# A spectral loop with the next batch's first tile ahead of the x transform

**Trace summary.** One profiled execution on the slowest core, in us unless ns is written; L12 is line 12 of the kernel. 1 busy time (PEld: TensorE's weight loads), 2 busy tenths in 40 slices (PEclk: granted clock), 3 DMA queues, 4 the chain that ended last, 5 costly groups with the idle time before them and its releaser, 6 DMA issues.

```text
span 1640.6 us, 43496 instructions
## 1 busy us (share of the span) xinstructions
PE 1501.0 (91%) x18000; PEld 635.5 (39%) x18000; DVE 1456.7 (89%) x1533; ACT 1295.0 (79%) x1487; POOL 81.9 (5%) x91
## 2 busy tenths in 40 slices
PE   4799999999899999999999999999999999999897
PEld 2354555445443343333333433333333334333211
DVE  3577777776699998999999999989999999999998
ACT  2244544444599999899999999998999999999997
POOL 2000000000010001000100100010001001000100
PEclk9899999999999999999999999999999999999999
DMA  9999999994925762676278357636761783576034
GB/s 203 194 219 240 227 223 232 213 220 112 202 27 130 194 155 44 166 175 125 52 186 218 42 129 188 160 47 156 173 136 42 195 206 53 125 183 160 4 104 128
DMA packets 202956, 245.55 MB, mean 150 GB/s; under 512 B 129800, under 2 KB 131152, under 8 KB 202800
## 3 DMA queue, kind: packets, MB, share of 16 engines
q1 hardware_dynamic: 200064, 236.15, 63.0%
q0 software_dynamic: 2736, 7.15, 1.4%
HBM read 161.46 MB, written 81.79 MB: 148 GB/s over the span
## 4 chain that ended last, share of the span: by engine, by line
PE 52%; issue 20%; ACT 20%; DVE 3%; DMA 2%; POOL 1%; SPq 0%; POOLq 0%; DVEq 0%; ACTq 0%; PEldq 0%
PE ps L623 33%; ACT y_buf L745 18%; PE ps L493 8%; PE ps L505 7%; DMA big_h<-x 2%; PE ps L481 1%; DVE big_h L1006 1%; PE ps L453 1%; ACT g_all L686 1%; ACT big_f L691 1%; DVE big_h L847 0%; PE ps L463 0%; PE ps L532 0%; PE ps L559 0%; SPq L357 0%
## 5 line engine op out<-in xcount | busy, mean ns | idle before, releaser
L745 ACT ACTIVATE y_buf<-ps,w_sel 128x1024 f32<-128x1024 f32 x576 | 621.2, 1114 | 67.4 <-PE ps L623 67.4
L1006 DVE SCALAR_TENSOR_TENSOR big_h<-y_buf,gate,big_h 128x2048 f32<-128x2048 f32 x287 | 664.4, 2345 | 4.5 <-ACT y_buf L745 2.4
L623 PE MATMUL ps<-big_f,w_sel 64*64 64x512 f32 x4608 | 597.7, 606 | 50.6 <-ACT y_buf L745 50.6
L1006 DVE SCALAR_TENSOR_TENSOR big_h<-y_buf,big_h 128x2048 f32<-128x2048 f32 x144 | 326.8, 2287 | 8.6 <-ACT y_buf L745 5.7
L745 ACT ACTIVATE y_buf<-ps,w_cols 128x1024 f32<-128x1024 f32 x288 | 312.5, 1113 | 21.2 <-PE ps L623 20.9
L623 PE MATMUL ps<-big_f,w_sh 64*64 64x512 f32 x2304 | 301.7, 602 | 17.0 <-ACT y_buf L745 16.9
L623 PEld LDWEIGHTS ps<-big_f,w_sel 64*64 64x64 f32 x4608 | 136.0, 132 | 410.0 <-ACT y_buf L745 303.2
L847 DVE CUSTOM_DVE_ANT_0 big_h<-big_h 128x576 f32<-128x576 f32 x256 | 177.9, 754 | 40.7 <-DMA big_h<-x 35.8
L856 DVE SCALAR_TENSOR_TENSOR big_h<-big_h,alpha,ps 128x1024 f32<-128x1024 f32 x144 | 183.3, 1273 | 14.5 <-PE ps L493 14.5
L691 ACT ACTIVATE big_f<-ps,febias 128x1024 f32<-128x1024 f32 x144 | 159.5, 1107 | 17.0 <-PE ps L505 17.0
L493 PEld LDWEIGHTS ps<-c_ix,g_all 64*64 64x64 f32 x3840 | 137.5, 134 | 81.9 <-issue 75.9
(11 more groups left out here) (142 smaller groups left out, 696.9 us busy)
## 6 DMA issues: line engine op xcount, KB each, us to landing
big_h<-x SPq DMA_DIRECT2D x128, 576.0 KB, 9.9
big_h<-x SPq DMA_DIRECT2D x144, 512.0 KB, 7.6
out<-big_h SPq DMA_DIRECT2D x142, 512.0 KB, 6.0
modes_scratch<-big_f POOLq DMA_DIRECT2D x16, 256.0 KB, 6.8
big_h<-modes_scratch SPq DMA_DIRECT2D x64, 64.0 KB, 3.4
big_h<-modes_scratch SPq DMA_DIRECT2D x112, 32.0 KB, 3.4
modes_scratch<-big_f POOLq DMA_DIRECT2D x16, 128.0 KB, 7.0
w_sel<-p_experts SPq DMA_DIRECT2D x32, 32.5 KB, 1.8
```

Of the source, the lines that this page charges most:

```text
L623: i = mm(ps[to, 2 * c + q, :], w[rows, :], big_f[rows, v * PAIR + p * BANK:v * PAIR + (p + 1) * BANK], start=True, stop=True)
L745: a(y_buf[m % YBUFS][:, :, c, :], ps[:, 2 * c:2 * c + 2, :], ACT.Gelu, bias=bias).then_inc(s_gelu, 1)
L1006: stt(hv, y_buf[m % YBUFS].rearrange("p q j n -> p q (j n)"), 0.5 if i < SBLOCKS else gate[:, k:k + 1], hv, MUL, ADD)\
```

**Old kernel.**

| | before |
|---|---|
| median of 3 runs | 1640.36 us (1639.0 to 1642.15) |
| the profiled execution | 1642.26 us, span 1640.6 us |
| TensorE matmul busy | 1501.0 us (91%) |
| VectorE busy | 1456.7 us (89%) |
| ScalarE busy | 1295.0 us (79%) |
| GpSimd busy | 81.9 us (5%) |
| mean granted TensorE clock | 0.985 |

**Task.**

```python
h = _group_norm(x, gn1_w, gn1_b)
h = _afno(h, w1, b1, w2, b2) + x       # 2D FFT, 32 x 32 modes mixed by two small matrices, inverse FFT, plus input
residual = h
h = _group_norm(h, gn2_w, gn2_b)
feats = _gelu(_c1(h, fe_w, fe_b))      # 1x1 convolution
# two shared 1x1 convolutions with gelu, averaged
# a gate from the mean of feats picks 4 of 16 experts, each a 1x1 convolution with gelu
return shared + sum_of_gated_experts + residual
```

**Patch.** In a pass of the loop, tile 0 of the next batch is now handled before the x transform of the batch in hand, on TensorE and ScalarE, and every other tile stands one place sooner in their lists. The last small matmul of the chain (`shift`, which makes the bias of the later convolution) leaves the end of its pass and is issued in the next pass, behind that first tile. VectorE does its last two tiles of squares before it reads the shift's result, and counts one more on its semaphore, since the first pass now issues a shift whose result is not used (its input is set to 0 first). The last pass, which has no tiles, issues the shift of the pass before and its own. Only the order of work changes otherwise.

```diff
--- before.py
+++ after.py
@@ -520,6 +520,14 @@
                     if not tiles and q >= 3:
                         srows(0, q - 3, bank=0)
 
+                def shift(b):
+
+                    pe.wait_ge(s_nb2, OPEN + b + 1)
+                    mm(ps[:, 6, 4:5], par["fe"][:, :], st[:, 20:21], start=True, stop=True).then_inc(s_fs, 1)
+
+                if tiles:
+                    tile(0)
+                shift(b - 1)
                 pe.wait_ge(s_tt, OPEN + (b + 1) * NG)
                 pe.wait_ge(s_stw, OPEN + 2 * b)
                 alone(pe)
@@ -533,7 +541,7 @@
                                        con["bx"][:, (xc * 2 + ri) * KR:(xc * 2 + ri + 1) * KR], tt_k[:, xc, ri, k:k + 8, :],
                                        start=(xc + ri == 0), stop=(xc + ri == 2))
                 i.then_inc(s_f2, 1)
-                tile(0)
+                tile(1 if tiles else 0)
 
                 pe.wait_ge(s_xk, b + 1)
                 pe.wait_ge(s_spec, OPEN + b)
@@ -548,22 +556,22 @@
                 pe.wait_ge(s_stat, 3 * b + 1)
                 mm(ps[:, 4, 0:1], sq_dup[:, :, :].rearrange("p a c -> p (a c)"), ones[:, :], start=True, stop=True)\
                     .then_inc(s_sums, 1)
-                tile(1)
+                tile(2 if tiles else 1)
 
                 pe.wait_ge(s_stat, 3 * b + 2)
                 mm(ps[:, 6, 2:4], con["grp_top"][:, :], st[:, 0:2], start=True, stop=True).then_inc(s_sums, 1)
-                tile(2)
+                tile(3 if tiles else 2)
 
                 pe.wait_ge(s_hm, b + 1)
                 for half in range(2):
                     i = mm(ps[:, 4 + half, :], par["w1"][:, :], h_modes[:, half * BANK:(half + 1) * BANK], start=True, stop=True)
                 i.then_inc(s_w1, 1)
-                tile(3)
+                tile(4 if tiles else 3)
                 pe.wait_ge(s_o1, b + 1)
                 for half in range(2):
                     i = mm(ps[:, 6 + half, :], par["w2"][:, :], o1[:, half * BANK:(half + 1) * BANK], start=True, stop=True)
                 i.then_inc(s_w2, 1)
-                tile(4)
+                tile(5 if tiles else 4)
 
                 pe.wait_ge(s_s, b + 1)
                 alone(pe)
@@ -576,15 +584,17 @@
                         i = mm(ps[p0:p0 + MODES, 4 + n // 8, (n % 8) * C:(n % 8 + 1) * C], s_k[rows, kx, :],
                                con["eye"][rows, rows], start=True, stop=True)
                 i.then_inc(s_st, 1)
-                tile(5)
-
-                tile(6)
+                tile(6 if tiles else 5)
+
+                tile(7 if tiles else 6)
                 pe.wait_ge(s_stat, 3 * b + 3)
                 mm(ps[:, 6, 0:2], con["grp_all"][:, :], st[:, 16:18], start=True, stop=True).then_inc(s_sums, 1)
-                tile(7)
-                pe.wait_ge(s_nb2, b + 1)
-                mm(ps[:, 6, 4:5], par["fe"][:, :], st[:, 20:21], start=True, stop=True).then_inc(s_fs, 1)
-                tile(8)
+                if tiles:
+                    tile(8)
+                else:
+                    tile(7)
+                    shift(b)
+                    tile(8)
 
             for q in range(NG):
                 f1(0, q)
@@ -703,21 +713,24 @@
                     if not tiles and q >= 4:
                         features(0, q - 4, bank=2)
 
+                if tiles:
+                    tile(0)
                 act.wait_ge(s_f2, OPEN + b + 1)
                 a(xk_modes.rearrange("p k c -> p (k c)").rearrange("p (a n) -> p a n", a=2), ps[:, 4:6, :], ACT.Copy)\
                     .then_inc(s_xk, 1)
-                for q in range(4):
-                    tile(q)
-                    if q == 2:
-                        act.wait_ge(s_w1, b + 1)
-                        a(o1.rearrange("p (a n) -> p a n", a=2), ps[:, 4:6, :], ACT.Gelu, bias=col(AB1)).then_inc(s_o1, 1)
-                tile(4)
+                ahead = 1 if tiles else 0
+                for q in range(3):
+                    tile(q + ahead)
+                act.wait_ge(s_w1, b + 1)
+                a(o1.rearrange("p (a n) -> p a n", a=2), ps[:, 4:6, :], ACT.Gelu, bias=col(AB1)).then_inc(s_o1, 1)
+                for q in range(3, 5):
+                    tile(q + ahead)
                 act.wait_ge(s_st, b + 1)
                 act.wait_ge(s_mfree, b + 1)
                 by_channel = ps[:, 4:6, :].rearrange("p a (n c) -> p c (a n)", c=C)
                 a(st_modes.rearrange("p (c n) -> p c n", c=C), by_channel, ACT.Copy).then_inc(s_stw, 1)
                 a(st_signed.rearrange("p (c n) -> p c n", c=C), by_channel, ACT.Copy, scale=con["sign"][:, 0:1]).then_inc(s_stw, 1)
-                for q in range(5, 9):
+                for q in range(5 + ahead, 9):
                     tile(q)
 
             for q in range(NG):
@@ -829,6 +842,7 @@
             dve.sem_inc(s_square, OPEN)
 
             dve.sem_inc(s_spec, OPEN)
+            dve.sem_inc(s_nb2, OPEN)
             dve.sem_inc(s_h, OPEN)
             dve.sem_inc(s_add, OPEN)
 
@@ -941,12 +955,12 @@
                 if not tiles:
                     image(0, 4, bank=0)
                 link(v.tensor_copy(scale2[:, bass.ds(b, 1)], s_(26)))
-                dve.wait_ge(s_fs, b + 1)
+                tile(6)
+                tile(7)
+                dve.wait_ge(s_fs, b + 2)
                 stt(febias[:, bass.ds(b, 1)], ps[:, 6, 4:5], -1.0, col(FEB), MUL, ADD).then_inc(s_spec, 1)
                 dve.wait_ge(s_spec, OPEN + b + 1)
                 assert n_chain[0] == CHAIN, n_chain
-                tile(6)
-                tile(7)
 
             for q in range(NG):
                 squares(0, q)
@@ -962,6 +976,7 @@
                 link(v.memset(wgt[0:C, 0:1], at_mean))
                 link(v.memset(wgt[C:P, 0:1], 0.0))
             v.memset(sq_dup[:, :, :], 0.0)
+            v.memset(st[:, :], 0.0)
             for t in (alpha, febias, scale2):
                 v.memset(t[:, B:B + 1], 0.0)
             for w in ("w1", "w2"):
```

**Outcome.** New time over old: 1.0048, so close to no change.

| | before | after |
|---|---|---|
| median | 1639.17 us (8 runs) | 1646.78 us (8 runs) |
| ratio after / before | | 1.0048, 95% interval 1.0034 to 1.0062 |
| span of the profiled execution | 1640.6 us | 1647.2 us |
| TensorE matmul busy | 1501.0 us | 1497.9 us |
| mean granted clock | 0.985 | 0.984 |

The change made the kernel slower by half a per cent. The whole difference of the two spans, 6.6 us, is there when the first convolution starts: 442.55 - 435.91 = 6.64 us. Behind it the kernels run alike.

The account below looks back on a forecast made before the run. The prediction took TensorE to set the spectral loop's pace, with loads capping the gain. Shorter passes, 8.8 us, plus regained clock, 3.6 us, made 12.4 us less: 1628 us, range 1618 to 1637.

Parts of the forecast that it names:

- The new tile fills the wait of 1.35 us ahead of the x transform: End of each spectral-loop pass: a 2.17 us forward transform fills TensorE's wait for ScalarE, saving 1.25 us per pass, 8.8 in seven.
- The clock is lost in two stretches: Turn of a pass: granted clock 0.91 in two 40 us stretches costs 7.2 us; filling TensorE's idle time regains 3.6 us.
- TensorE is hardly ever kept by a load: Spectral loop: TensorE sets the pace, busy 37.55 of 40 us, and loads hardly ever keep it from work.
- the chain keeps as many tiles between its links: Chain of small matmuls in a pass: as many tiles between links as before, so no new wait on VectorE.
- VectorE's last squares no longer wait for the shift: End of a pass: these squares lose a 0.58 us wait, freeing slots for loads a little sooner.
- Loads cap the gain through their share: Spectral loop: DMA share 1.04 in the full stretch, 0.99 and 0.94 in others, leaves room for only some per cent.
- A gain in the passes reaches the end whole: Whole kernel: the 12.4 us expected from the spectral loop was taken in full off the total time, giving 1628 us.
- The strongest way to a slower kernel: Spectral loop: TensorE meets unloaded tiles, the clock drops in four or five more passes, 3.6 us each, near 1650; slower: 0.08.

**Why the prediction was wrong.**

The main cause: TensorE's tiles went one place ahead and VectorE's squares did not. A slot is loaded again only when both engines have read it, so the loads came hardly sooner, and in the loop TensorE stood 18.0 us before tiles that had not landed, where the kernel before stood 0.5 us (both from 120 to 380 us). With full loads and VectorE's squares of tiles 2 to 6 moved one place sooner as well, the new order took 1635.64 us instead of 1646.78, with 3.95 us of such waits; the same squares moved in the kernel before gave 1641.33, no gain. With half of each load left out, so that a load lands in 3.9 us instead of 10.6, the new order took 1630.18 us and the old one 1638.68; with full loads they took 1646.78 and 1639.17.

- *The new tile fills the wait of 1.35 us ahead of the x transform, and a pass gets 1.25 us shorter.* The mechanism and the size were right. The wait is gone in every pass, and where no tile was late a pass took 43.0 us against 44.25.
- *The clock is lost in two stretches, 7.2 us together, and filled idle time gives back half, 3.6 us.* The mechanism was right, the size too small, since two stretches of 40 us stood for the whole loop. Before the change only two of the seven passes took 44.2 us; the five others took 45.9 to 47.9, 14 us above that in all. Where the tiles were there, all of it came back: with the squares in step the granted clock was 1.00 from 200 to 340 us, and with half loads the new order began its last pass 14.4 us sooner than the old one, where 12.4 were forecast. In the changed kernel as it was, two waits for loads in its second pass and one in its sixth brought the lower level back: behind a wait of 4.69 us a tile took 3.79 us instead of 2.17. The Trainium skill, page "TensorE: Matmul & The Clock Gate", section "HAM oscillation — how this bites in real kernels", describes this form: TensorE waits for a transfer and begins the next work at the lower level. The trace agrees in that place: 3.79 against 2.17 us.
- *TensorE is hardly ever kept by a load, and the chain keeps as many tiles between its links, so nothing new is waited for.* This is the step that failed: waits for loads were put at nothing, and 18.0 us of them came. It counted the places of the chain and took the absence of waits before as room to move. The right question was who frees a slot last. In the kernel before, VectorE was the later reader for 23 of 52 slots; after the change for 49. Being earlier on an engine that is no longer the last reader brings no load forward; it only uses up the lead that the loads had.
- *VectorE's last squares no longer wait for the shift, which frees slots a little sooner.* No gain from it shows: with the shift and these two squares moved alone the kernel took 1641.54 us, ratio 1.0006 (0.9984 to 1.0027).
- *Loads cap the gain through their share, near 1.* The cap was not the cause. With the squares in step, transfers at a share of 1.05 fed passes of 43.0 us. The changed kernel lay under that cap where its longest waits began, at 0.78 and 0.77 in the stretches from 80 to 120 us.
- *A gain in the passes reaches the end whole.* The sum implied this, and it did not hold. From the last x transform's start to the first convolution the new order took 53.4 us, the old one 48.55. 3.4 us of it is the x transform at the lower clock, behind 1.14 and 1.42 us of idle time where the old order had three waits of 0.46, 0.42 and 1.26. The prediction did not look at the last pass, which has no tile to put in the gap. With 24 matmuls on constants put there the x transform took 7.09 us again, yet the stretch still took 53.0 us: a stop of 4.80 us without a releaser had come to lie inside the 128 matmul records that transpose the modes. That the place of this stop costs the gain is read from the timeline and not shown by a run.
- *The strongest way to a slower kernel was that TensorE, one tile further ahead, runs into tiles not yet loaded, near 1650 us.* That is what happened, and a slower kernel was given 8 in 100. The price came out near for another reason than the one given: it was counted as lost clock, 3.6 us in each of four or five passes, but only two passes before had a clock left to lose. What cost the time was the waiting itself, while the mean granted clock from 70 to 385 us rose from 0.96 to 0.98.

The sum for the two spans: the last pass starts 1.8 us later instead of some 12 us sooner, and the stretch behind it is 4.85 us longer; 6.6 us in all.

**What to carry to other kernels.**

Where two engines read a buffer before it is loaded again, moving one of them ahead brings a load forward only as long as it is the later reader; after that it lives on the lead that the loads have. Move both lists by the same step, and count in the load queue's own waits which engine ends them. An engine that never waits for a load may have little lead left: look for how long each tile had landed before it was read, not whether there were waits. And read the last, different pass of a loop by itself: a gap filled by the next pass's work is open there.

**What the runs showed of the hardware.**

- A fall of the granted clock needs no single long stop, and nearly the same waits do not always bring it. In the kernel before, the x transform at 110.27 us stood behind waits of 0.50, 0.37 and 1.35 us and took 7.09 us; those at 154.52 and 246.66 stood behind 0.49, 0.39, 1.35 and 0.51, 0.37, 1.35 and took 10.12 and 10.13. At 202.43 the waits were 1.01 and 1.35, and it took 7.09.
- In the straight code of the last pass TensorE stops once for 4.6 to 4.9 us without a releaser in the profile, while the DMA share is 1.03 to 1.04. The old order of tiles has it too: 4.59 us with the shift alone, and in the kernel before 1.50 us of waiting for VectorE, two matmul records, and 2.19 us of stop. The stop keeps its place in TensorE's list. The changed kernel has one matmul call more ahead of it in this code than the kernel before, which is two records, and its stop comes two records sooner behind the x transform's start. The filler adds 48 records, and the stop comes 47 records sooner. In the stop (in the kernel before, up to half a microsecond ahead of it) one packet of 16 KB of the queue that the profile names instruction begins to move, in each of five traces. That TensorE waits there for its own instructions fits all of this; no run tested it.
